# In long tiles, P of two heads of four transposed by DMAs, the second through a single buffer

**Trace summary.** How to read it: one execution, slowest core, us unless ns; L and a number is a source line. 1 busy time by engine, 2 the same in 40 slices (tenths; PEclk the granted TensorE clock), 3 DMA queues, 4 the chain that set the end, 5 groups by cost and what they waited for, 6 DMA issues and landing times.

```text
span 3550.2 us, 54571 instructions; the slowest of 8 cores (3527.6 to 3550.2 us)
## 1 busy us (share of the span) xinstructions
PE 3354.1 (94%) x18612; PEld 1768.9 (50%) x18612; DVE 2351.1 (66%) x4751; ACT 1149.5 (32%) x1792; POOL 120.2 (3%) x106
## 2 busy tenths in 40 slices
PE   6999989898888899889999999999999999999996
PEld 2776655555555555444444444444444444444442
DVE  2665589888888776448665555555576766655556
ACT  0000049999998766534100000000011121200103
POOL 0000000000011111100000000000000000000000
PEclk9999989999999999999999999999999999999998
DMA  9632224434444866778111111231122222211114
GB/s 170 116 72 59 50 52 66 73 70 73 73 71 79 152 110 102 119 213 297 57 36 40 39 39 39 63 83 63 62 91 92 84 100 85 75 51 39 60 39 166
DMA packets 267630, 303.40 MB, mean 85 GB/s; under 512 B 180064, under 2 KB 190432, under 8 KB 257504
## 3 DMA queue, kind: packets, MB, share of 16 engines
q1 hardware_dynamic: 259488, 262.16, 29.7%
q0 software_dynamic: 7872, 37.75, 6.7%
HBM read 238.13 MB, written 71.43 MB: 87 GB/s over the span
## 4 chain that ended last, share of the span: by engine, by line
PE 82%; issue 5%; DVE 4%; DMA 4%; ACT 3%; SPq 0%; DVEq 0%; POOL 0%; ACTq 0%; another core or an unknown queue 0%; POOLq 0%
PE ps L557 34%; PE ps L572 16%; PE ps L400 6%; PE ps L427 5%; PE ps L493 5%; PE ps L453 4%; PE ps L395 3%; PE ps L389 3%; PE ps L469 2%; DMA rd<-rr 2%; PE ps L523 2%; DVE Sbig L822 2%; ACT PTs L652 1%; PE ps L496 1%; DMA wk<-wk_in 1%
## 5 line engine op out<-in xcount | busy, mean ns | idle before, releaser
L557 PE MATMUL ps<-x2T,dec 128*128 128x512 bf16 x5632 | 1217.7, 379 | 5.4 <-DVE yst L1025 2.8
L557 PEld LDWEIGHTS ps<-x2T,dec 128*128 128x128 bf16 x5632 | 551.3, 98 | 671.1 <-issue 8.2
L572 PE MATMUL ps<-dec,hT 128*128 128x512 bf16 x2656 | 576.8, 379 | 8.6 <-DVE hT L1008 3.2
L822 DVE TENSOR_SCALAR_CACHE_REDUCE Sbig<-ps 128x1024 f32<-128x1024 f32 (+3 forms) x464 | 500.3, 1106 | 62.7 <-PE ps L427 23.6
L572 PEld LDWEIGHTS ps<-dec,hT 128*128 128x128 bf16 x2656 | 259.2, 98 | 326.2 <-issue 18.2
L878 DVE TENSOR_SCALAR dec<-X 128x512 uint16<-128x512 uint16 x792 | 183.4, 288 | 350.5 <-PE ps L572 214.2
L427 PE MATMUL ps<-K,Qt 128*128 128x512 bf16 (+2 forms) x1264 | 379.7, 367 | 36.0 <-DVE Sbig L822 25.1
L729 ACT ACTIVATE sil<-ps 128x512 f32<-128x512 f32 x176 | 95.7, 595 | 966.3 <-PE ps L557 960.2
L493 PE MATMUL ps<-PTs,V 128*128 128x384 bf16 (+3 forms) x1208 | 348.5, 349 | 50.6 <-ACT Oraw L641 27.4
L890 DVE TENSOR_TENSOR dec<-dec,X 128x2048 bf16<-128x2048 f16 x264 | 323.5, 1225 | 27.4
L621 ACT ACTIVATE Pbig<-Sbig,mneg 128x2048 bf16<-128x2048 f32 x192 | 321.0, 1672 | 26.0 <-DVE mneg L847 24.3
(11 more groups left out here) (103 smaller groups left out, 2842.3 us busy)
## 6 DMA issues: line engine op xcount, KB each, us to landing
X<-units_in SPq DMA_DIRECT2D x264, 256.0 KB, 2.6
Rsb<-rd SPq DMA_DIRECT2D x64, 256.0 KB, 6.8
xs<-x_in POOLq DMA_DIRECT2D x7, 2048.0 KB, 18.0
x2d<-r SPq DMA_DIRECT2D x12, 1024.0 KB, 9.1
wq<-wq_in POOLq DMA_DIRECT2D x4, 2048.0 KB, 82.1
qd<-Qst SPq DMA_DIRECT2D x64, 128.0 KB, 1.8
Qt<-qd SPq DMA_DIRECT2D x16, 512.0 KB, 7.1
ond<-Ost SPq DMA_DIRECT2D x16, 512.0 KB, 8.6
```

The costliest lines, as they stand in the source:

```text
L557: ins = te.matmul(bank(4 * (m % 2) + 2 * up + half), wt[:, n, 128 * b:128 * b + 128], x2T[:, 4 * n + b, 512 * half:512 * half + 512], star ...
L572: ins = te.matmul(bank(tt), hT[:, 11 * n + b, 128 * tt:128 * tt + 128], wt[:, n, :], start=(b == 0 and n == 0), stop=(b == 10 and n == 3))
L822: v.tensor_scalar(S_row(s)[:, 1024 * e:1024 * e + wid], sbuf2(n)[:, :wid], -SCALE, None, ALU.mult, ALU.min, accum_out=mm[:, s % 4, e:e + 1 ...
```

**Timings so far.**

- timed runs, lowest / median / highest: 3555.4 / 3954.69 / 4008.64 us
- profiled execution, its own time: 3551.76 us
- its span: 3550.2 us
- PE / DVE / ACT busy over the span: 94% / 66% / 32%
- chain of waits, share of PE: 82%
- DMA read / written: 238.13 / 71.43 MB

**Computes.**

```python
q = (x @ Wq.T)   # 16 heads of 128
k = (x @ Wk.T)   # 4 KV heads
v = (x @ Wv.T)
q, k = rope(q), rope(k)
scores = einsum('bhqd,bhkd->bhqk', q, k) * DH ** -0.5
mask = iq >= ik - 128            # causal, 128 ahead allowed
attn = softmax(where(mask, scores, -inf))
out = einsum('bhqk,bhkd->bhqd', attn, v) @ Wo.T
x = layernorm(x + out)
...                              # FP4 feed-forward, RMS norm
x = layernorm(x + ffn(x))
```

**Patch.** Head 1 of each long unit is treated as head 0: its P goes in even and odd order into Pbig[0], and a DMA transposes it into Td1, of which there is one. PE transposes, and ACT and DVE evict, 256 columns a pair instead of 384. The products with Td1 run two pairs at a time, so that they end halfway through a unit; then the next transpose may start (tH1). The rows of heads 0 and 1 are scored up to an even number of blocks, the extra block masked with a tile of -1e30, and head 0 of an odd count has its exponential in two pieces instead of three.

```diff
@@ -91,15 +91,18 @@
 def by_dma(u, hh):
-    return u < 32 and hh == 0
-
-
-def pieces(n, dma=False):
+    return u < 32 and hh < 2
+
+
+def row_blocks(s):
+
+    n = U_BLK[s // 4]
+    return n + n % 2 if by_dma(s // 4, s % 4) else n
+
+
+def pieces(n):
     if n <= 17:
         return [(0, 128 * n)]
-    if dma and n % 2:
-
-        return [(0, 2048), (2048, 128 * n - 128), (128 * n - 128, 128 * n)]
     return [(0, 2048), (2048, 128 * n)]
@@
+    Td1 = sb("Td1h", 120, [128, 32, 128], BF16)
...
@@
-    dPT = sem("dPT")
+    dPT, dPT1, tH1 = sem("dPT"), sem("dPT1"), sem("tH1")
+    gNeg = sem("gNeg")
...
@@
+            te.wait_ge(gNeg, 1)
...
@@ -416,7 +423,7 @@
                             te.wait_ge(dMk[k % 2], 16 * (k // 2 + 1))
                         if n >= 2:
                             te.wait_ge(vS, n - 1)
-                        b1 = min(8 * e + 8, U_BLK[u])
+                        b1 = min(8 * e + 8, row_blocks(s))
                         for b0 in range(8 * e, b1, 4):
                             w = 128 * (min(b0 + 4, b1) - b0)
                             c0 = 128 * (b0 - 8 * e)
@@ -431,7 +440,7 @@
                                 c1 = 128 * (b - 8 * e)
                                 ins = te.matmul(
                                     sbuf2(n)[:, c1:c1 + 128], ident[:],
-                                    mask[k % 2][:, int(b > 0), :],
+                                    neg[:] if b == U_BLK[u] else mask[k % 2][:, int(b > 0), :],
                                     start=False, stop=(b == masked[-1]))
                         ins.then_inc(tQK, 1)
                     elif kind == "T":
@@ -447,7 +456,7 @@
                         j, n = e - PAIR0[u], pair_rows(e)
                         if e == 0:
                             te.wait_ge(dIf, 16)
-                        h0 = 1 if u < 32 else 0
+                        h0 = 2 if u < 32 else 0
                         for hh in range(h0, 4):
                             c0 = 128 * (hh - h0)
                             ins = te.transpose(
@@ -481,10 +490,23 @@
                             te.wait_ge(aO, u)
                         j, n = e - PAIR0[u], pair_rows(e)
                         g = u % 4
-                        w = 384 if u < 32 else 512
+                        w = 256 if u < 32 else 512
                         both = bf(PTs[e % 4][:n, :w]).rearrange("p (q t) -> p q t", t=2)
                         if u < 32 and j == 0:
                             te.wait_ge(dPT, 16 * (u + 1))
+                            te.wait_ge(dPT1, 16 * (u + 1))
+
+                        if u < 32 and j > 0:
+                            for jj in range(2 * j - 2, min(2 * j, U_PAIR[u])):
+                                n1 = pair_rows(PAIR0[u] + jj)
+                                for t in range(2):
+                                    ins = te.matmul(
+                                        bank(6)[:, 128:256],
+                                        Vs[jj // 2][:n1, 2 * (jj % 2) + t,
+                                                    128 * g:128 * g + 128],
+                                        Td1[:n1, 2 * jj + t, :], start=False, stop=False)
+                                if jj == U_PAIR[u] - 1:
+                                    ins.then_inc(tH1, 1)
                         for t in range(2):
                             val = Vs[j // 2][:n, 2 * (j % 2) + t, 128 * g:128 * g + 128]
                             first = j == 0 and t == 0
@@ -596,26 +618,26 @@
             def exp_piece(s, x):
                 u, hh = divmod(s, 4)
                 mine = by_dma(u, hh)
-                a, b = pieces(U_BLK[u], mine)[x]
-                last = x == len(pieces(U_BLK[u], mine)) - 1
+                a, b = pieces(row_blocks(s))[x]
+                last = x == len(pieces(row_blocks(s))) - 1
                 if x == 0:
                     sc.wait_ge(vM, s + 1)
                     if s == 128:
                         sc.wait_ge(aE, 128)
                     if s == 0:
-                        sc.wait_ge(gLp, 2)
+                        sc.wait_ge(gLp, 1)
                     if mine and u >= 1:
-                        sc.wait_ge(dPT, 16 * u)
+                        sc.wait_ge(dPT1 if hh else dPT, 16 * u)
+                    if s == 131:
+                        sc.wait_ge(dPT1, 16 * 32)
                     if hh == 0 and u >= 2:
                         sc.wait_ge(vRc, u - 1)
-                    if hh == (1 if u < 32 else 0) and u >= 2:
+                    if hh == (2 if u < 32 else 0) and u >= 2:
                         sc.wait_ge(tT, PAIR0[u - 1])
                 if mine:
-                    m = min(b - a, 256)
-                    src = S_row(s)[:, a:b].rearrange("p (g j t) -> p g t j", t=2, j=m // 2)
-                    dst = Pd[:, a:a + max(b - a, 256)].rearrange(
-                        "p (g t j) -> p g t j", t=2, j=128)[:, :, :, :m // 2]
+                    src = S_row(s)[:, a:b].rearrange("p (g j t) -> p g t j", t=2, j=128)
+                    dst = P_row(s)[:, a:b].rearrange("p (g t j) -> p g t j", t=2, j=128)
                 else:
                     src, dst = S_row(s)[:, a:b], P_row(s)[:, a:b]
                 ins = sc.activation(dst, src, AF.Exp,
@@
-                    w = 384 if PAIR_UNIT[e] < 32 else 512
+                    w = 256 if PAIR_UNIT[e] < 32 else 512
...
@@
-                        w = 384 if PAIR_UNIT[e] < 32 else 512
+                        w = 256 if PAIR_UNIT[e] < 32 else 512
...
@@
-            gp.memset(Pd[:, 3584:4096], 0.0).then_inc(gLp, 1)
+            gp.memset(neg[:], NEG).then_inc(gNeg, 1)
...
@@ -1185,6 +1207,13 @@
                         sy.wait_ge(vR, NROPE)
                     sy.dma_start_transpose(out=Td[u % 2][:, :2 * U_PAIR[u], :],
                                            in_=Pd[:, :256 * U_PAIR[u]]).then_inc(dPT, 16)
+                if s % 4 == 3 and s < 128:
+                    u = s // 4
+                    sy.wait_ge(aE, 4 * u + 2)
+                    if u >= 1:
+                        sy.wait_ge(tH1, u)
+                    sy.dma_start_transpose(out=Td1[:, :2 * U_PAIR[u], :],
+                                           in_=Pbig[0][:, :256 * U_PAIR[u]]).then_inc(dPT1, 16)
                 while stored < NWJ and W_SLOT[4 * stored + 3] < s:
                     sy.wait_ge(vWe, stored + 1)
                     sy.dma_start(out=r1d[stored // 4][:, 512 * (stored % 4):
```

More of the change, by code:

```diff
@@ L230, in build_program @@
     ident = sb("ident", 206, [128, 128], BF16)
+    neg = sb("neg", 169.5, [128, 128], BF16)
     identf = sb("identf", 169, [128, 128], F32)
@@ L326, in P_row @@
         u, hh = divmod(s, 4)
-        return Pbig[(3 * u + hh - 1) % 6] if hh else Pd
+        return (Pd, Pbig[0], Pbig[3 * (u % 2) + 1], Pbig[3 * (u % 2) + 2])[hh]
     EPI = {140 + 9 * j: j for j in range(8)}
@@ L426, in _ @@
                                 masked.append(U_BLK[u] - 1)
+                            if b0 <= U_BLK[u] < min(b0 + 4, b1):
+                                masked.append(U_BLK[u])
                             ins = te.matmul(
@@ L630, in _ @@
                     up, hp = divmod(s - 1, 4)
-                    todo = list(range(len(pieces(U_BLK[up], by_dma(up, hp)))))
+                    todo = list(range(len(pieces(U_BLK[up]))))
                 if todo:
@@ L810, in _ @@
                     ul = (s - 5) // 4
-                    np_ = len(pieces(U_BLK[ul], ul < 32))
+                    np_ = len(pieces(U_BLK[ul]))
                     v.wait_ge(aE, 4 * ul + 4)
@@ L817, in _ @@
                         n = CH0[s] + e
-                        wid = 128 * (min(8 * e + 8, U_BLK[u]) - 8 * e)
+                        wid = 128 * (min(8 * e + 8, row_blocks(s)) - 8 * e)
                         if e == 0 and s >= 2:
```

**Predicted.** The prediction took ACT and DVE together to bound the long tiles, PE close behind. ACT's 38 us saved, less added work, left some 31 us; about 24 us was expected through, giving 3530 us against 3555, range 3498 to 3565.

**After the run.** Change in run time: -0.47%.

The kernel after takes 3553.16 us (median of 16 runs, lowest 3541.39), the one before on the same chips 3570.52 us (16 runs, lowest 3555.4). The ratio is 0.9953, 95% interval 0.9940 to 0.9966: about 17 us of 3565 less, 12 to 21, within the 2% that count as the same.

What follows compares the result with a forecast made beforehand.

Steps and rivals of the forecast that it cites:

- the band within 2%: Whole time: within 2% of the kernel before, chance 0.84; faster by over 2% 0.10, slower by over 2% 0.06.
- the level of 3555 us: Whole kernel: the time before the change, 3555 us, against which 3530 us was expected.
- ACT was to lose some 31 us: Long tiles: narrower evictions save ACT 38 us; extra pieces, permuted writes and added columns leave some 31 us less.
- DVE was to lose 7 us: Long tiles: DVE's 107 evictions save 14 us, the padding costs 7 us, so 7 us less.
- the discount: Long tiles: of ACT's 31 us less, only about 24 us expected, as DVE takes over as the limit.
- only work taken from ACT and DVE together shortens a row: Long tiles: ACT and DVE hand score-bank halves back and forth, busy 92.99 and 89.84 in 100 us; PE close behind.
- The prediction's way to the slow side: Long units: two transposes share a queue, exceed the slack, PE waits some 3 us in each of 32; about 3625 us.
- taking turns: Long tiles, a follow-up's theory: relieving ACT or DVE makes it wait for the other; both together bring 22 to 32 us.

**Why the direction was right and the size was not.**

The prediction said 3530 us, 25 less than 3555, within 3498 to 3565. Measured is a ratio of 0.9953, or 17 us less (12 to 21); the medians that it compares are 3550.9 and 3567.6 us. The direction and the band within 2% held, and the time lies in the range. But the gain was forecast too large, and the level of 3555 us was the lowest run of the kernel before, some 12 us under its median, so the level from which the 25 us were taken was off as well.

**The work of ACT and DVE was sized nearly rightly.** ACT was to lose some 31 us and loses 26.1 in the long tiles (574.3 to 548.1 us busy, mean of the cores): its evictions went from 480 to 373 ns, 107 ns less where 117 were reckoned. DVE was to lose 7 us and loses 7.6: its evictions from 552 to 419 ns, against 128 more columns in rows of odd count. With only the padding of the rows to an even number of blocks added to the kernel before, DVE's work grew by 7.5 us and the stretch of the long tiles by 2.9.

**The step that failed is the discount.** The prediction said that ACT is the fullest, that "DVE at 90% gains almost nothing and takes over as the limit", and yet put down 24 of ACT's 31 us, a share of 0.77 that no row gave. It also said that only work taken from ACT and DVE together shortens a row, and with ACT alone relieved the long tiles became shorter all the same. The stretch of the long tiles, from the first to the last of the 32 DMA transposes of head 0, became 10.0 us shorter (621.1 to 611.1, mean of 8 cores), not 24. The main cause is that ACT's work is worth only about a third of its length there: with ACT's evictions narrowed alone, by 30.3 us of busy time, the stretch shortened by 9.0 us, a share of 0.30 and nearly all of what the whole change brings. ACT runs ahead and waits for the row's extreme from DVE; that wait went from 31.5 to 47.5 us with the narrower evictions alone, and to 50.0 us with the whole change.

**No engine is the limit by itself.** With DVE's work cut by 26.4 us alone the stretch shortened by 6.8, a share of 0.26, and with PE's cut by 36.5 us by 5.7, a share of 0.16. ACT and DVE together gave 17.0 us, about the sum. By shares, the change's 26.1 us of ACT and 7.6 us of DVE are worth 7.8 + 2.0 = 9.8 us, and its 30 us of PE another 4.7, so 14.5 where 10.0 are measured.

**PE's clock stood at half for longer.** PE's granted clock fell to half, 1.2 GHz, in short spells after PE had stood idle, most often waiting for ACT to evict a finished unit (Oraw); that wait rose from 22.3 to 28.5 us on core 5 between 500 and 1112 us. The time at half clock rose from 1.7 us in the kernel before to 8.4 in the kernel after, and to 19.6 when 30 us more of PE's products were left out of the kernel after, which moved the stretch by only 2.1. By the differences between cores a microsecond at half clock goes with 0.36 us of stretch, so the spells may have taken some 2.4 us of the change's gain and some 4 us of the other's, an estimate; no run removed them, so this part of the account is argued and not shown.

The Trainium skill, Perfetto Trace Analysis, section Identifying the Most-Contended Engine, says to find the engine with the highest occupancy and to optimize that one first. By that it is ACT, busy 574.3 of 621.1 us, 92%, against 89% for DVE, and in the stretches ACT's relief had the largest share, though not clearly so. It is the size that occupancy does not tell here, 0.30 of the relief for ACT and 0.26 for DVE.

**The transposes did little harm.** The prediction's way to the slow side was a second transpose that lands late, against a slack of two rows, "some 12 us". 128 rows in 620.7 us make 9.7 us for two, so the slack was smaller than said. The transpose landed in 6.8 us (median, core 5), and PE waited for it 2.0 us on that core and between nothing and 6.1 us on the others, not 3 us in each of 32 units; 4 of the 18 spells at half clock came after such a wait. With the second transposes cut to a fraction, so that the DMA share fell from 0.69 to 0.48, the stretch did not shorten (613.4 against 611.1 us).

**What stays open.** The whole time fell by about 17 us and the long tiles account for 10. In all seven other kernels with a ratio, too, the whole gained 2 to 5 us more than the stretch. All stretches are compared with the one profiled execution of the kernel before, 3551.76 us, which lies below all 16 of its timed runs beside the kernel after; the profile of the kernel after, 3541.39 us, is the lowest of its runs, and these two differ by 10.4 us. So the shares may be too low by what that one profile was faster. By the ratios of whole times the reliefs of ACT, DVE and PE are worth 11.4, 10.0 and 9.6 us, shares of 0.38, 0.38 and 0.26, with 95% intervals of 0.25 to 0.51, 0.14 to 0.62 and 0.08 to 0.46. By these the three shares sum up to about 1, by the stretches to 0.72; the runs don't tell which. With PE, ACT and DVE all relieved, the stretch lost 22.4 us against a sum of 18.9, so taking turns explains a few microseconds at most.

**What to carry to other kernels.**

Where three engines are each about 90% busy and hand rows around in a fixed order, do not price a saving by its busy time, and do not pick one of them as the limit: expect about a third of what the fullest is spared (0.30 by the stretch here, 0.38 by the whole time). The wait that will swallow the rest can be read beforehand, as the one that already stands in front of that engine (here ACT's 31.5 us for the row's extreme from DVE). Look, too, at PE's granted clock after the change: in the kernel after it stood at half for 8.4 us and, with more of PE's products left out, for 19.6, and a saving on PE can go that way. A cheap way to learn the share is to narrow one operand on one engine and look at the stretch between two marks of the stage: its 8 cores lay within 3 to 8 us of each other in one profile, where the ratio of whole times had an interval 8 to 19 us wide. The difference between one execution and the next is not in that spread, so the kernel compared with should be profiled more than once.

**What the runs showed of the hardware.**

The 32 transposes into Td1 move 26.75 blocks of 32,768 bytes each on average, 0.88 MB, and land in 6.8 us (median, core 5): about 130 GB/s, the issue included, with 0.69 of the DMA engines' time in use. The Trainium skill, Advanced Engine Details and Errata, section X-Bar Transpose (TRN2), gives an expected 350 to 400 GB/s per core; here, with other traffic beside it, the measurement is about a third of that. One that moves a single pair lands in 2.4 us, so 4.4 of the 6.8 us go with the size; by these two, the blocks beyond the first pair move at some 180 GB/s, an estimate.

A product of V with 128 moving columns costs PE less than the 220 ns that its row shows: leaving out some 756 of them in the stretch of the kernel after took 30.0 us of PE's busy time, 40 ns each, and some 760 in that of the kernel before 36.5 us, 48 ns each. In the first the longer time at half clock hides a part.

PE's granted clock stood at 1.2 GHz for 1.7 us in the long tiles of the kernel before, for 8.4 in the kernel after, and for 19.6 with more of PE's products left out of it (means of the cores). In the kernel after each of the 18 falls came in or right after a wait of PE, of 1.3 to 3.2 us, and the clock was mostly back at 2.4 GHz after about 3.4 us. Less work for PE alone does not bring it about: with as many products left out of the kernel before the clock did not fall at all there, on the four cores read.
